# Moving two 128x128 transpositions within each period of a linear-attention and mixture-of-experts kernel

## The chip, the cores and the metric

The kernel runs on one core of one Trainium2 chip, in one launch, all in float32. The metric is the device time of that launch in microseconds (us). Before the change it was 272.86 us, the median of 3 runs (270.9 to 274.46).

## What is computed

16 sequences (batches in the code) of 256 tokens and 128 features pass through one transformer layer. First, linear attention with 16 heads whose feature map is the square of the inner product; then a mixture of 8 experts of which each token keeps only one, the last by number of its two best.

```python
x = x + attention(layernorm(x), Wq, Wk, Wv, Wo)
x = x + moe(layernorm(x), gate_w, gate_b, w1, b1, w2, b2)

# attention, in effect, per head:  A = causal((q k^T / 4) ** 2)
#   o = (A v) / (A.sum(-1) + 1e-5) ; out = concat(o) @ Wo
# moe: softmax(x @ gate_w + gate_b), top 2 of 8 get their score wi as a weight;
for i in range(n_exp):
    h = relu(xf * wi @ w1[i] + b1[i]); y = h @ w2[i] + b2[i]
    out = where(wi > 0, y, out)
```

## The kernel before

Five engines run hand-written queues of instructions that are tied by semaphores. The work has two phases. In the first, attention and routing go batch by batch; in the second, 39 tiles of 128 routed rows go through the experts. The change lies in the first phase alone.

The first phase is a software pipeline over periods p = -1 to 16. In period p, several batches are at different stages: `nxt` = p + 1 is normalised and transposed, `new` = p is projected to queries, keys and values, `core` = p - 1 has its scores made, squared, masked and its first two products with V, `late` = p - 2 has its last two products with V and its division, `tail` = p - 3 has the output projection, the residual and the statistics of the second norm. Every second period also does the routing for a pair of batches: `logits` in even p from 4 on, `choice` in odd p from 5 on.

The scores of a batch are made in four groups of four heads, g = 0 to 3, which all use the same four PSUM banks `sc`. `score_group(b, g)` on TensorE (PE) waits for `square(b, g - 1)` on ScalarE (ACT), since that reads `sc`; `square` (L409) waits for the scores. `mask` on GpSimd (POOL, L539) then clears the upper triangle, and `weigh(b, g)` on PE multiplies by V into the bank `av`. So a period of PE has four stretches, each from one score group to the next. In this text they are called

- stretch A: score group 0, then the output projection (`project_o(tail)`) and the query projection (`project_q(new)`),
- stretch B: score group 1, then `weigh(late, 2)` and `weigh(late, 3)`,
- stretch C: score group 2, then `project_k(new)`, in odd p from 5 on `prefix(choice)` (five small matmuls on the one-hot choice), `project_v(new)`, and before the change `transpose_xn(nxt)`,
- stretch D: score group 3, then `weigh(core, 0)` and `weigh(core, 1)`.

`norm1_apply(b)` on VectorE (DVE, L635) writes the normalised rows `xn[b % 2]` with two instructions, one per 128 tokens, and then a small product `std1` (L638). It raises `xn_ready`. `transpose_xn(b)` turns these two 128x128 blocks into the PSUM bank `p6` (L1034 in the trace). `project_q(new)` writes the same bank, and `copy_q(new)` on ACT (L426) reads it and raises `q_ready`, for which `transpose_xn` waits. After `square(core, 3)`, ACT copies the transposed rows from `p6` to `xnT` (`copy_xnT`, L421), from which the next period's projections read.

DVE's order in a period before the change: `norm1_stats` (even p, for a later pair of batches, L623 and L628), `residual(tail)` (L705, L707) and `norm2_stats(tail)` (L713, L717), in choice periods `route_sum`, `route_score`, `route_onehot` (L771 to L789, of which L786 writes the one-hot choice for `prefix`), then `norm1_apply(nxt)`, `spread(late)` and `divide(late)` (L685 to L701), `part_k(new)` (L673), `gate_x(new)` (L678), in choice periods `route_place` to `route_rows` (L794 to L821), in logits periods `route_logits` to `route_best` (L735 to L759).

POOL's order in a period: masks 0 to 3, with small roots behind mask 0 (odd p) or mask 1 (even p), and, from p = 6 on, `scatter(send)` between mask 2 and mask 3, which issues two indirect DMAs (L567).

All matmuls are recorded under the helper `mm` (L1031), all transpositions under `transpose` (L1034).

Of the kernel before, what the change touches and what calls it, by code (L numbers as in the profile page):

```python
# [7 lines left out]
def after(engine, semaphore, count):  # L8

    if not (isinstance(count, int) and count <= 0):  # L10
        engine.wait_ge(semaphore, count)


def attention_moe_kernel(nc, x, Wq, Wk, Wv, Wo, gate_w, gate_b, w1, b1, w2, b2, out):
# [8 lines left out]
    P = 128  # L23
    NTK = L // P
# [51 lines left out]
    with ctx:  # L76
        def sb(name, shape, dt=fp32):
            return ctx.enter_context(nc.sbuf_tensor(name, shape, dt))

        def sem(name):  # L80
            return ctx.enter_context(nc.semaphore(name))
# [41 lines left out]
        xn = [sb(f"xn{i}", [P, NTK, D]) for i in range(2)]  # L123
# [64 lines left out]
        av, p5, p6, p7 = [ctx.enter_context(nc.psum_tensor(n, [P, 512], fp32)) for n in ("av", "p5", "p6", "p7")]  # L188
# [24 lines left out]
        xn_ready = sem("xn_ready")  # L213
        tn_done = sem("tn_done")
# [3 lines left out]
        q_ready = sem("q_ready")  # L218
# [58 lines left out]
        def pair_of(p, lag):  # L277

            return (p - lag) // PAIR if 0 <= p - lag < NB and (p - lag) % PAIR == 0 else None

        def ln1_count(b):

            return b + 1 if b < PAIR else b // PAIR + PAIR
# [334 lines left out]
        def _(dve):  # L618
# [12 lines left out]
            def norm1_apply(b):  # L631
                dve.wait_ge(ln1_rstd, ln1_count(b))
                after(dve, tn_done, b - 1)
                for j in range(NTK):
                    ins = nc.vector.tensor_scalar(xn[b % 2][:, j, :], rows[:, b, j, 0:D], mv1[:, b, j, 0:1],  # L635
                                                  rstd1[:, b, j:j + 1], ALU.subtract, ALU.mult)
                ins.then_inc(xn_ready, 1)
                nc.vector.tensor_tensor(std1[:, b, :], ve1[:, b, :], rstd1[:, b, :], ALU.mult)  # L638
# [24 lines left out]
            for i in range(2):  # L663
                for r in range(2):
                    last = nc.vector.memset(v_ext[i][:, :, r, :, SUB * r + HD:SUB * r + HD + 1], 1.0)
# [182 lines left out]
            def first_counts(parts):  # L848

                ntile, step = parts[0:2]  # L850
                dve.wait_ge(counts_read, EARLY)
                dve.wait_ge(q_ready, NB)
                tabled(nc.vector.tensor_scalar(ntile_i[:, :], base[0:1, :], 1.0 / P, REGION / P + whole(False),
                                               ALU.mult, ALU.add))
                tabled(nc.vector.tensor_copy(ntile, ntile_i[:, :]))
                nc.vector.tensor_scalar(step, ntile, -float(P), float(REGION), ALU.mult, ALU.add)
# [56 lines left out]
            for p in PERIODS:  # L913
                if p == NB:
                    first_counts(first)
                    tiles_before(first)
                    tiles_passed(first)
                    tiles_packed(first)
                    table_done(first, 0, tile_row)
                new, late, tail, nxt = of(p, 0), of(p, LATE), of(p, TAIL), of(p, -1)  # L920
                stats, logits, choice = pair_of(p, -4), pair_of(p, LOGITS), pair_of(p, CHOICE)
                if stats is not None and p > 0:
                    norm1_stats((PAIR * stats, PAIR * stats + 1), ln1_count(PAIR * stats))
                if tail is not None:
                    residual(tail)
                    norm2_stats(tail)
                if choice is not None:
                    route_sum(choice)
                    route_score(choice)
                    route_onehot(choice)  # L930
                if nxt is not None and nxt > 0:
                    norm1_apply(nxt)
                if late is not None:
                    spread(late)
                    divide(late)
                if p == NB:
                    first_left(first)
                if new is not None:
                    part_k(new)
                    gate_x(new)  # L940
                if p == 0:
                    norm1_stats((2, 3), ln1_count(2))
                    norm1_stats((4, 5), ln1_count(4))
                if choice is not None:
                    route_place(choice)
                    route_taken(choice)
                    route_rows(choice)
                if logits is not None:
                    if logits == 0:
                        dve.wait_ge(bias_in, 16)  # L950
                    route_logits(logits)
                    route_ahead(logits)
                    route_best(logits)
# [75 lines left out]
        def _(pe):  # L1029
# [3 lines left out]
            def transpose(o, i):  # L1033
                return nc.tensor.transpose(o, i, ident[:, :])  # L1034

            def score_group(b, g):


                if g == 0:
                    pe.wait_ge(q_ready, b + 1)  # L1040
                if g < 2:
                    pe.wait_ge(k_ready[g], b + 1)
                after(pe, squared, GROUPS * b + g)
                q, k, at = q_sb[b % 2], k_sb[b % 2][g % 2], (g // 2) * L
                for c in range(GH):
                    strip = slice(STRIP * c, STRIP * (c + 1))
                    mm(sc[:, c, P:SW], k[strip, at:at + P], q[strip, at:at + L])
                for c in range(GH):
                    strip = slice(STRIP * c, STRIP * (c + 1))
                    last = mm(sc[:, c, 0:P], k[strip, at + P:at + L], q[strip, at + P:at + L])  # L1050
                last.then_inc(scored, 1)

            def weigh(b, g):
                gg, r = g // 2, g % 2
                pe.wait_ge(masked, GROUPS * b + g + 1)
                if g == 0:
                    pe.wait_ge(v_ready, b + 1)
                    after(pe, u_ready, b)
                    if b == 0:
                        pe.wait_ge(gate_made, 3)  # L1060
                v, half = v_ext[b % 2], gg * L
                for c in range(GH):
                    mm(av[STRIP * c:STRIP * (c + 1), half:half + L], v[:, 0, r, GH * gg + c, :],
                       scores[g][:, c, 1:3, :], start=r == 0, stop=False)
                for c in range(GH):
                    last = mm(av[STRIP * c:STRIP * (c + 1), half + P:half + L], v[:, 1, r, GH * gg + c, :],
                              scores[g][:, c, 0, :], start=False, stop=r == 1)
                last.then_inc(av_done, 1)

            def transpose_xn(b):  # L1070
                pe.wait_ge(xn_ready, b + 1)
                after(pe, q_ready, b)
                for j in range(NTK):
                    last = transpose(p6[:, j * P:(j + 1) * P], xn[b % 2][:, j, :])
                last.then_inc(tn_done, 1)

            def project_q(b):
                pe.wait_ge(xnT_ready, b + 1)
# [49 lines left out]


            pe.wait_ge(dve_const, 2)  # L1130
            transpose_xn(0)
            pe.wait_ge(wk_in, 16)
            pe.wait_ge(xnT_ready, 1)
            project_k(0)
# [4 lines left out]
            for p in PERIODS:  # L1139
                new, core, late, tail = of(p, 0), of(p, CORE), of(p, LATE), of(p, TAIL)  # L1140
                nxt, choice = of(p, -1), pair_of(p, CHOICE)
                if core is not None:
                    score_group(core, 0)
                if core == 0:
                    gate_output()
                    project_v(0)
                if tail is not None:
                    project_o(tail)
                if new is not None and new > 0:
                    project_q(new)  # L1150
                if core is not None:
                    score_group(core, 1)
                if late is not None:
                    weigh(late, 2)
                    weigh(late, 3)
                if core is not None:
                    score_group(core, 2)
                if new is not None and new > 0:
                    project_k(new)
                if choice is not None:  # L1160
                    prefix(choice)
                if new is not None and new > 0:
                    project_v(new)
                if nxt is not None and nxt > 0:
                    transpose_xn(nxt)
                if core is not None:
                    score_group(core, 3)
                    weigh(core, 0)
                    weigh(core, 1)

# [82 lines left out]
```

## Time and profile before

| | |
|---|---|
| time, median of 3 runs | 272.86 us |
| time of the profiled execution | 272.37 us |
| its span, first to last instruction | 270.3 us |
| PE busy | 243.0 us (90%) |
| PE loading weights (overlaps PE) | 197.7 us (73%) |
| DVE busy | 197.7 us (73%) |
| ACT busy | 169.6 us (63%) |
| POOL busy | 165.8 us (61%) |
| mean granted clock of PE | 0.993 |

A busy share is an average over the two phases. The periods with scores run from 11.6 to about 177 us of the span, the experts' tiles behind. "PEld" is the loading of the stationary operand; a float32 matmul shows as two records of it and two of the matmul. The ends of matmul records are modelled, so the starts of loads are the better marks. A bracket behind a row tells how long the engine stood idle before it and what ended that.

### The profile page before, as it was taken

To read this page: it belongs to the slowest core of one execution; us is meant where nothing else is said; L and a number is where in the kernel's file an instruction comes from. 1 tells how busy PE (TensorE), PEld (TensorE's weight loads), DVE (VectorE), ACT (ScalarE), POOL (GpSimd) and SP (SyncE) were. 2 spreads that over 40 slices of the span, in tenths; PEclk is the share of its full clock that TensorE was granted. 3 is DMA by queue.
4 is the path that set the end of the run, shared out by engine and by line. 5 is a ranking of instruction groups with operands and counts; after the bars stand their busy time and mean duration, and the time that the engine had idled before them with its cause. 6 is when DMAs were issued, how large, how long until landed. Compare 5 with 4: busy or idle time off the path is not lost.

```text
span 270.3 us, 8979 instructions
## 1 busy us (share of the span) xinstructions
PE 243.0 (90%) x3045; PEld 197.7 (73%) x3045; DVE 197.7 (73%) x710; ACT 169.6 (63%) x313; POOL 165.8 (61%) x190
## 2 busy tenths in 40 slices
PE   0978999999999999999999999677998999999993
PEld 0765776777777777777767766446988999999993
DVE  5364476887799899899799798797888555555562
ACT  2477677677777767767767777544555556565550
POOL 7065463754777787786766667850577775454454
PEclk9999999999999999999999999997999999999999
DMA  3589999999920000000000000457566479876400
GB/s 94 160 271 335 361 361 353 356 358 359 355 72 20 2 22 21 2 24 22 2 20 24 2 22 20 123 140 176 178 177 169 124 214 307 198 203 169 148 29 9
DMA packets 31692, 40.57 MB, mean 150 GB/s; under 512 B 3442, under 2 KB 24468, under 8 KB 31648
## 3 DMA queue, kind: packets, MB, share of 16 engines
q1 hardware_dynamic: 29376, 35.76, 43.6%
q0 software_dynamic: 2272, 4.25, 4.6%
q8 instruction: 25, 0.41, 0.7%
q14 instruction: 19, 0.16, 0.2%
HBM read 17.98 MB, written 22.48 MB: 150 GB/s over the span
## 4 chain that ended last, share of the span: by engine, by line
PE 68%; ACT 17%; POOL 5%; issue 4%; DVE 4%; ACTq 0%; DVEq 0%; POOLq 0%
PE sc L1031 33%; PE p L1031 25%; ACT scores L409 17%; PE av L1031 7%; PE p L1034 3%; POOL expert_rows L567 2%; POOL scores L539 1%; POOL out L580 1%; DVE gap L748 0%; DVE scaled L735 0%; POOL rstd L556 0%; DVE logit L737 0%; ACT hT L489 0%; DVE shifted L741 0%; POOL rstd L548 0%
## 5 line engine op out<-in xcount | busy, mean ns | idle before, releaser
L409 ACT ACTIVATE scores<-sc 128x1536 f32<-128x1536 f32 x64 | 92.9, 1451 | 45.2 <-PE sc L1031 45.2
L539 POOL TENSOR_SCALAR_AFFINE_SELECT scores<-scores 128x1024 f32<-128x1024 f32 x64 | 71.2, 1114 | 43.0 <-ACT scores L409 42.4
L1031 PE MATMUL sc<-q_sb,k_sb 32*128 32x256 f32 (+1 forms) x1024 | 59.8, 347 | 11.6 <-ACT scores L409 8.1
L1031 PEld LDWEIGHTS sc<-q_sb,k_sb 32*128 32x128 f32 x1024 | 47.8, 184 | 28.7 <-issue 16.9
L580 POOL DMA_INDIRECT out<-y_sb,xr x39 | 38.4, 983 | 27.4 <-DVE y_sb L972 22.2
L1031 PE MATMUL av<-scores,v_ext 128*32 128x256 f32 (+1 forms) x1024 | 48.7, 329 | 1.3 <-POOL scores L539 1.1
L489 ACT ACTIVATE hT<-sc,b_sb 128x128 f32<-128x128 f32 x78 | 24.5, 364 | 35.9 <-PE sc L1031 35.9
L1031 PE MATMUL sc<-xwT,w_t 128*128 128x128 f32 x312 | 42.3, 279 | 0.0
L1031 PEld LDWEIGHTS av<-scores,v_ext 128*32 128x32 f32 x1024 | 28.6, 109 | 16.7 <-POOL scores L539 1.6
L960 DVE TENSOR_SCALAR hT<-sc,b_sb 128x128 f32<-128x128 f32 x78 | 23.9, 347 | 22.9 <-PE sc L1031 20.5
L567 POOL DMA_INDIRECT expert_rows<-rows,slot_i x32 | 32.8, 1024 | 10.3 <-issue 7.7
L1031 PEld LDWEIGHTS sc<-xwT,w_t 128*128 128x128 f32 x312 | 38.8, 196 | 0.0
L1031 PE MATMUL av<-w_sb,hT 128*128 x160 | 22.8, 285 | 1.4 <-ACT hT L489 1.2
L1031 PEld LDWEIGHTS av<-w_sb,hT 128*128 128x128 f32 x160 | 19.4, 191 | 4.0 <-issue 3.3
L1031 PE MATMUL p<-w_sb,hT 128*128 x152 | 21.0, 281 | 0.9 <-ACT hT L489 0.8
L482 ACT ACTIVATE xw<-xr 128x128 f32<-128x128 f32 x39 | 19.9, 510 | 1.9 <-DMA xr<-expert_rows 1.9
L1031 PEld LDWEIGHTS p<-w_sb,hT 128*128 128x128 f32 x152 | 18.4, 191 | 2.3 <-issue 1.8
L1031 PE MATMUL p<-xnT,wk_sb 128*128 128x256 f32 x64 | 19.0, 421 | 0.6 <-ACT xnT L421 0.6
L685 DVE STREAM_TRANSPOSE u_sb<-av 128x512 f32<-128x512 f32 x16 | 11.4, 713 | 10.0 <-PE av L1031 10.0
L673 DVE TENSOR_SCALAR k_sb<-p,parity 128x512 f32<-128x512 f32 x16 | 11.8, 740 | 7.6 <-ACT k_sb L432 7.6
L1031 PE MATMUL p<-xnT,wq_sb 128*128 128x256 f32 x64 | 17.3, 395 | 0.0
L635 DVE TENSOR_SCALAR xn<-rows,mv,rstd 128x128 f32<-128x128 f32 x32 | 15.9, 539 | 0.4 <-POOL rstd L548 0.3
(133 smaller groups left out, 322.8 us busy)
## 6 DMA issues: line engine op xcount, KB each, us to landing
expert_rows<-pad_rows SPq DMA_DIRECT2D x11, 1572.0 KB, 18.3
w_t<-in_L_ffn_w SPq DMA_DIRECT2D x39, 256.0 KB
xr<-expert_rows SPq DMA_DIRECT2D x39, 65.5 KB, 2.8
rows<-in_L_attn_hidden_states SPq DMA_DIRECT2D x16, 128.0 KB, 2.6
out<-y_sb,xr POOLq DMA_INDIRECT x39, 3.1
b_sb<-in_L_ffn_b SPq DMA_DIRECT2D x1, 512.0 KB, 5.6
expert_rows<-rows,slot_i POOLq DMA_INDIRECT x32, 2.5
wk_sb<-in_L_attn_Wk SPq DMA_DIRECT2D x1, 128.0 KB, 2.2
```

Source lines behind the costliest of these rows:

```text
L409: nc.scalar.activation(scores[g][:, :, :, :].rearrange("p c a t -> p c (a t)"), sc[:, :, 0:SW], ACT.Square, scale=Q_SCALE).then_inc(square ...
L482: nc.scalar.activation(xw[t % 2][:, :], xr[t % XR][:, 0:D], ACT.Identity, bias=xr[t % XR][:, MEAN:MEAN + 1], scale=xr[t % XR][:, FACTOR:FA ...
L489: ins = nc.scalar.activation(hT[t % 2][:, c * P:(c + 1) * P], up_bank[t % 2][0][:, c * P:(c + 1) * P], ACT.Relu, bias=b1_sb[:, bass.ds(e * ...
L539: nc.gpsimd.affine_select(out=scores[g][:, :, 0:2, :], in_=scores[g][:, :, 0:2, :], compare_op=ALU.is_ge, fill=0.0, base=0, pattern=[[0, G ...
L567: nc.gpsimd.indirect_dma_start(out=region, out_offset=bass.IndirectOffsetOnAxis(ap=slot_i[:, b, j:j + 1], axis=0), in_=rows[:, b, j, :], i ...
L580: nc.gpsimd.indirect_dma_start(out=out.rearrange("b l d -> (b l) d"), out_offset=bass.IndirectOffsetOnAxis(ap=xr[t % XR][:, IDCOL:IDCOL + ...
L635: ins = nc.vector.tensor_scalar(xn[b % 2][:, j, :], rows[:, b, j, 0:D], mv1[:, b, j, 0:1], rstd1[:, b, j:j + 1], ALU.subtract, ALU.mult)
L673: nc.vector.tensor_scalar(k_sb[b % 2][1][:, :], p5[:, :], parity[:, 1:2], None, ALU.mult).then_inc(k_ready[1], 1)
L685: nc.vector.transpose(u_sb[:, :, :, :, :].rearrange("p n g r w -> p g n (r w)"), av[:, :].rearrange("p (g n w) -> p g n w", g=NG, w=STRIP) ...
L960: ins = nc.vector.tensor_scalar(hT[t % 2][:, c * P:(c + 1) * P], up_bank[t % 2][1][:, at:at + P], b1_sb[:, bass.ds(e * FC + c, 1)], 0.0, A ...
L1031: return nc.tensor.matmul(o, lhsT=l, rhs=r, start=start, stop=stop)
L1034: return nc.tensor.transpose(o, i, ident[:, :])
```

## The change

On PE, `transpose_xn` takes one block j at a time. Block 0 of batch `nxt` goes behind score group 1, in front of `weigh(late, 2)` (stretch B), together with the two waits; block 1 goes behind score group 3, in front of `weigh(core, 0)` (stretch D), and raises `tn_done`. Both leave stretch C. On DVE, `norm1_apply(nxt)` goes to the head of the period. ACT and POOL are left as they are.

```diff
@@ DVE, loop over periods
                 new, late, tail, nxt = of(p, 0), of(p, LATE), of(p, TAIL), of(p, -1)
                 stats, logits, choice = pair_of(p, -4), pair_of(p, LOGITS), pair_of(p, CHOICE)
+                if nxt is not None and nxt > 0:
+                    norm1_apply(nxt)
                 if stats is not None and p > 0:
                     norm1_stats((PAIR * stats, PAIR * stats + 1), ln1_count(PAIR * stats))
                 if tail is not None:
@@
                     route_sum(choice)
                     route_score(choice)
                     route_onehot(choice)
-                if nxt is not None and nxt > 0:
-                    norm1_apply(nxt)
                 if late is not None:
                     spread(late)
                     divide(late)
@@ PE
-            def transpose_xn(b):
-                pe.wait_ge(xn_ready, b + 1)
-                after(pe, q_ready, b)
-                for j in range(NTK):
-                    last = transpose(p6[:, j * P:(j + 1) * P], xn[b % 2][:, j, :])
-                last.then_inc(tn_done, 1)
+            def transpose_xn(b, j):
+                if j == 0:
+                    pe.wait_ge(xn_ready, b + 1)
+                    after(pe, q_ready, b)
+                ins = transpose(p6[:, j * P:(j + 1) * P], xn[b % 2][:, j, :])
+                if j == NTK - 1:
+                    ins.then_inc(tn_done, 1)
@@
             pe.wait_ge(dve_const, 2)
-            transpose_xn(0)
+            for j in range(NTK):
+                transpose_xn(0, j)
@@ PE, loop over periods
                 if core is not None:
                     score_group(core, 1)
+                if nxt is not None and nxt > 0:
+                    transpose_xn(nxt, 0)
                 if late is not None:
                     weigh(late, 2)
                     weigh(late, 3)
@@
                 if new is not None and new > 0:
                     project_v(new)
-                if nxt is not None and nxt > 0:
-                    transpose_xn(nxt)
                 if core is not None:
                     score_group(core, 3)
+                if nxt is not None and nxt > 0:
+                    transpose_xn(nxt, 1)
+                if core is not None:
                     weigh(core, 0)
                     weigh(core, 1)
```

## Rows read from the trace of the kernel before

**Rows 1.** The page: busy time and share of the span, by engine
```profile
PE 243.0 (90%) x3045; PEld 197.7 (73%) x3045; DVE 197.7 (73%) x710; ACT 169.6 (63%) x313; POOL 165.8 (61%) x190
```

**Rows 2.** Chain of waits in order of time (start, us, what), stretch C of period 9
```profile
99.44 0.94 PE sc L1031 x16
100.37 1.74 PE p L1031 x13
```

**Rows 3.** Timeline (start, us, what, [idle before]), period 8, stretches C and D
```profile
89.15 0.74 PEld L1031 LDWEIGHTS sc<-q_sb,k_sb 32*128 32x128 f32 x16 [0.39 <-ACT scores L409]
...
90.16 1.45 ACT L409 ACTIVATE scores<-sc 128x1536 f32<-128x1536 f32 x1 [1.05 <-PE sc L1031]
...
90.77 0.64 PEld L1031 LDWEIGHTS p<-wv_sb,xnT 128*128 128x128 f32 x4
...
91.33 0.26 PEld L1034 LDWEIGHTS p<-ident,xn 128*128 128x128 f32 x2
...
91.76 0.74 PEld L1031 LDWEIGHTS sc<-q_sb,k_sb 32*128 32x128 f32 x16 [0.17 <-ACT scores L409]
...
94.33 0.77 PEld L1031 LDWEIGHTS sc<-q_sb,k_sb 32*128 32x128 f32 x16 [0.46 <-issue]
```

**Rows 4.** Timeline, weight loads of period 9, a choice period, stretches B and C
```profile
97.81 1.24 PEld L1031 LDWEIGHTS av<-scores,v_ext 128*32 128x32 f32 x32
...
101.06 0.10 PEld L1031 LDWEIGHTS p<-onehot,before 128*128 128x128 bf16 x1
...
101.38 0.53 PEld L1031 LDWEIGHTS p<-wv_sb,xnT 128*128 128x128 f32 x4
...
101.83 0.26 PEld L1034 LDWEIGHTS p<-ident,xn 128*128 128x128 f32 x2
...
102.26 0.74 PEld L1031 LDWEIGHTS sc<-q_sb,k_sb 32*128 32x128 f32 x16 [0.17 <-issue]
```

**Rows 5.** Timeline, weight loads of periods 15 and 16, which hold no transposition
```profile
161.79 0.74 PEld L1031 LDWEIGHTS sc<-q_sb,k_sb 32*128 32x128 f32 x16 [0.39 <-ACT scores L409]
...
163.73 0.53 PEld L1031 LDWEIGHTS p<-wv_sb,xnT 128*128 128x128 f32 x4
...
164.39 0.74 PEld L1031 LDWEIGHTS sc<-q_sb,k_sb 32*128 32x128 f32 x16
...
172.07 0.74 PEld L1031 LDWEIGHTS sc<-q_sb,k_sb 32*128 32x128 f32 x16 [0.39 <-ACT scores L409]
...
174.58 0.74 PEld L1031 LDWEIGHTS sc<-q_sb,k_sb 32*128 32x128 f32 x16 [1.76 <-ACT scores L409]
```

**Rows 6.** Groups by line and shape, PE, 84.07 to 166 us (count | us, mean ns)
```profile
L1034 PE MATMUL p<-ident,xn 128*128 128x128 f32 x14 | 2.7, 273 | 0.0
```

**Rows 7.** Timeline, DVE and POOL (and ACT's copy_q), period 9
```profile
95.15 1.52 DVE L759 SCALAR_TENSOR_TENSOR best<-rank,number 128x32 f32<-128x32 f32 x1
...
96.85 0.59 ACT L426 COPY q_sb<-p 128x512 f32<-128x512 f32 x1
96.87 1.10 POOL L539 TENSOR_SCALAR_AFFINE_SELECT scores<-scores 128x1024 f32<-128x1024 f32 x1 [0.25 <-ACT scores L409]
...
99.01 0.19 DVE L786 TENSOR_TENSOR onehot<-key,chosen 128x32 bf16<-128x32 f32 x1
...
99.34 1.39 DVE L635 TENSOR_SCALAR xn<-rows,mv,rstd 128x128 f32<-128x128 f32 x2
...
99.46 1.19 POOL L539 TENSOR_SCALAR_AFFINE_SELECT scores<-scores 128x1024 f32<-128x1024 f32 x1 [0.16 <-ACT scores L409]
```

**Rows 8.** Timeline, DVE and POOL at the head of period 8
```profile
86.08 0.15 DVE L821 SCALAR_TENSOR_TENSOR slot_i<-chosen,taken 128x4 int32<-128x4 f32 x1
...
86.58 1.10 POOL L539 TENSOR_SCALAR_AFFINE_SELECT scores<-scores 128x1024 f32<-128x1024 f32 x1 [0.65 <-ACT scores L409]
...
88.54 0.57 DVE L635 TENSOR_SCALAR xn<-rows,mv,rstd 128x128 f32<-128x128 f32 x2
```

**Rows 9.** Timeline, DVE at the head of period 5
```profile
54.49 0.42 DVE L705 TENSOR_TENSOR rows<-p,rows 128x256 f32<-128x256 f32 x1 [0.44 <-PE p L1031]
```

## The prediction, made from the kernel before

> **What bounds the kernel now.** I read the page's busy shares first. PE is busy 90% of the span [rows 1], which makes PE the suspect, but a share says nothing of a stretch. The chain of waits, in order of time, shows which work ends last: through the whole first phase it alternates between one square on ACT (1.46 us) and score groups on PE, and in a period its only long stay on PE besides the scores is in stretches A and C. In a choice period stretch C has a piece of 1.74 us in 13 matmuls [rows 2], where other periods have 1.52 us in 8 (the prefix's five are the difference). Then I took the timeline of two neighbouring periods and measured from score group to score group by the starts of PE's weight loads, since those aren't modelled.
>
> Stretch C, from group 2 to group 3: 2.61 us in period 8 (89.15 to 91.76) [rows 3], 2.82 us in period 9 (99.44 to 102.26) [rows 2, 4]. Stretch B is 2.52 us, stretches A and D 2.57 to 2.6. In each stretch one loop of ACT and PE is the floor: scores, 1.00 us later the square, 1.45 us of it, 0.05 us or more to the next group. Period 16, with nothing but the scores in stretch C, shows the floor: 172.07 to 174.58, 2.51 us [rows 5]. Stretches B and D have idle time of the weight loader in front of the next group: 0.39 and 0.46 us [rows 3]. They wait for ACT. In stretch C the loader comes from the transpositions and rests 0.17 us, in the even period as in the odd one [rows 3, 4]. I read that as the handover from one kind of load to the next: in period 9 the square starts 1.00 us behind the group, so it has ended at 99.44 + 1.00 + 1.45 = 101.89, and the rest is still 0.17. So C is bound by PE in both kinds, by 0.3 us in choice periods and barely in the others, where the square ends at 90.16 + 1.45 = 91.61 and the last load of a transposition at 91.33 + 0.26 = 91.59 [rows 3].
>
> **What leaves stretch C.** Two transpositions per period, in periods 1 to 14: 28 loads and 28 matmuls of L1034. Their price comes from period 15, which has keys, prefix and values in stretch C and no transposition: 161.79 to 164.39 is 2.60 us, against 2.82 in period 9 [rows 2, 4, 5]. From the start of the values' loads to the next group it is 0.66 us there (163.73 to 164.39) and 0.88 in period 9 (101.38 to 102.26). Both give 0.22 us. Periods 5, 7, 9, 11 and 13 are of this kind (each 2.82 us long): 5 x 0.22 = 1.10 us.
>
> In the other nine the square becomes the bound once the transpositions go. The values' loads end at 90.77 + 0.64 = 91.41, plus 0.13 (the rest in period 15, 163.73 + 0.53 = 164.26 to 164.39) gives 91.54, but the square ends at 91.61 and the quickest handover seen is 0.05 us (period 16's 2.51 less 1.01, from 89.15 to 90.16 in period 8, and 1.45). So group 3 could start at 91.66 and not 91.76: 0.10 us, and not more, since 2.51 us is the floor. If the 0.15 us behind that square is ACT's own, it is nothing. I take 0.10, as the trace's nearest row (period 16) bears it out, and keep 0 for the range: 9 x 0.10 = 0.90 us. Period 0 has no scores, and nothing there is on the path.
>
> **What stretches B and D take on.** One transposition each. No row shows one between a score group and a weighing. Its price is at least 0.11 us (half of 0.22) and at most the 0.27 us that a single matmul record of it lasts [rows 6]. Stretch B can hide 0.39 us less a handover of 0.13 to 0.17, so 0.22 to 0.26; stretch D 0.29 to 0.33 [rows 3]. The low price is hidden in both, the high one sticks out by 0.01 to 0.05 in B. Should a transposition between two groups of small tiles cost as much as both do in C with their rest (91.33 to 91.76, 0.43 us), B would lengthen by up to 0.2 and D by up to 0.14, 14 times: 4.8 us. I take nothing, because a load of 0.13 us is what the neighbouring row shows, and keep the high end for the range. ACT's copy of the transposed rows comes behind square 3, over 1 us after transposition 1 is issued, so it isn't late. The wait for `q_ready` is met: `copy_q` ends at 96.85 + 0.59 = 97.44 [rows 7] and the transposition would be due at 97.81 [rows 4]. Everything in B is queued behind this wait: both weighings of `late`, hence DVE's `spread`, and score group 2, hence squares 2 and 3. `spread` runs 0.1 to 0.2 later where it now starts at once; DVE has 0.58 us idle before `part_k` in period 8 that covers it. No DMA is moved, and SP's and POOL's queues keep their order.
>
> **What moving the normalisation does.** The rows must be ready 0.1 us before the first weighing's load, which is at 97.81 in period 9 and, as far ahead of group 2 (1.63 us), at 87.52 in period 8 [rows 2 to 4]. The two instructions take 0.57 us when nothing hinders them [rows 8]. In period 9 they took 1.39 us, beside a mask of 1.19 instead of 1.10 us: the first started ahead of the mask and held it up by about 0.1, the second stood until the mask had ended at 100.65 and ended 0.08 later, at 100.73 [rows 7]. So a mask that has begun shuts these instructions out to its end. The Trainium skill, in "SBUF — State Buffer", section "Who interferes with whom", states this as an exclusive lock on a port pair that DVE and GpSimd share, held for the whole instruction by whichever issued first. The trace agrees, with 1.39 against 0.57 us; the rule by itself speaks against placing the normalisation beside mask 0.
>
> In period 9 DVE comes free at 95.15 + 1.52 = 96.67, and mask 0 starts at 96.87 [rows 7]. The first new instruction runs from 96.7 to about 97.0, the mask takes its turn at 97.0 and ends near 98.07, the second instruction ends at 98.15. The transposition then starts at 98.2 instead of 97.81, the weighings' loads run 98.35 to 99.59, and group 2 starts at about 99.74 where it started at 99.44: a loss of 0.30 us (0.15 if the handover is quicker, 0.5 if the full 0.27 us counts and the handover is longer). Periods 7, 9, 11 and 13 are alike; 4 x 0.30 = 1.20 us. In these, DVE's residual and routing come about 1.5 us later too. The one-hot choice, now there at 99.20 [rows 7], would come at 100.7 if free, and up to 101.3 if mask 1 shuts out its two-input instructions. Prefix would then want it at 101.06 + 0.30 = 101.36, so this just about holds; I count it at nothing and keep 0.1 per period.
>
> In period 8 DVE is free at 86.08 + 0.15 = 86.23, the second instruction would start at about 86.5, before mask 0 at 86.58 [rows 8], and the rows are ready at 86.8 against 87.52: no loss. In periods 1 to 6 DVE has no scatter before it and is idle ahead of the residual, 0.44 us in period 5 [rows 9], so the rows are early and nothing is lost.
>
> **The sum.** -1.10 - 0.90 + 1.20 = -0.8 us. Against the profiled execution's 272.37 us (span 270.3 and 2.1 around it) this gives 271.6. That execution lies 0.5 under the median of the runs shown, 272.86, which is what the change is compared with, so I forecast 272.86 - 0.8 = 272.1 us. A change of 2% (5.5 us) is about what a measurement of this kernel can tell from none; this is far inside.
>
> **The rivals.** (1) *The whole gain.* The second normalisation slips in ahead of mask 0 in the odd periods as well, and no stall arises: -2.0 us, 270.9. For it: DVE is free 0.2 us before the mask. Against: one instruction takes 0.28 of that. Chance 0.17.
>
> (2) *Slower: mask 0 overtakes both normalisations.* DVE's freedom at the head of a period hangs on mask 3, which stands behind mask 2 and two scatters in POOL's queue, while mask 0 hangs on the score loop. If stretch C shrinks by 0.2, mask 0 comes 0.2 earlier against DVE. It decides from the point where mask 0 starts before DVE is free: 0.20 us earlier in odd, 0.35 in even periods [rows 7, 8]; from 0.1 earlier, the even ones already lose the second instruction. Then the rows are ready one instruction after the mask, at 97.97 + 0.07 + 0.28 = 98.3, and group 2 is 0.5 late in each of the periods 7 to 14: 8 x 0.5 - 2.0 = +2.0 us, 274.9. For it: the margins are as small as the gain. Against: a stall in B moves the masks back again. Chance 0.25.
>
> (3) *The transpositions don't fit under B and D*, at the high price above: +4.8 - 2.0 + 1.2 = +4.0 us, 276.9. Against: the loader's idle 0.39 and 0.46 us. Chance 0.06.
>
> (4) *Nothing in the nine plain periods*: ACT's 0.15 us stays behind square 2, so the sum is -1.10 + 1.20 = +0.1, 273.0. Chance 0.12.
>
> My forecast has the remaining 0.40. The range 270.6 to 275.0 takes in (1), (2) and (4) and leaves out (3) and the edges of chance in the runs. Faster by over 2% would need 5.5 us where all that leaves C is 2.0: 0.01. Slower by over 2% needs (3) and (2) together: 0.04. Within 2%: 0.95.
>
> **What would show it.** Stretch C at 2.60 us in choice periods and 2.51 in the others shows the gain; 2.60 in all shows (4). Weight loads of L1034 directly behind the scores in B with no idle in front of them in periods 1 to 6, and about 0.35 us idle in 7, 9, 11 and 13 ended by DVE L635, with that line at about 1.4 us for the pair, shows the stall. L635 blocked in the even periods from 8 on shows (2). Stretches B and D lengthened in periods 1 to 6 show (3). I'd be wrong altogether if the prefix waited long for L786, or if the scatter's phase moved so that the next batch's rows were late in every period.

## The result: 2.35% slower

The changed kernel takes 279.16 us (median of 10 runs, 276.92 to 281.14) against 272.80 of the kernel before in the same comparison (10 runs): 6.4 us more, a ratio of 1.0235 with a 95% interval of 1.0192 to 1.0278. So it is slower, and whether by more than 2% the interval leaves open. I had forecast 272.1 us, slightly faster, and a range that ended at 275.0; the time lies above that range.

The page of the changed kernel (time of this execution 277.5 us, span 275.8) first: busy time by engine, then the granted clock in 40 slices, then the chain by engine.

```profile
PE 248.6 (90%) x3045; PEld 200.6 (73%) x3045; DVE 201.1 (73%) x710; ACT 169.9 (62%) x313; POOL 165.4 (60%) x190
...
PEclk9977999999999999999999999998899999999999
...
PE 58%; DVE 24%; issue 6%; ACT 6%; POOL 5%; DVEq 0%; POOLq 0%; ACTq 0%
```

The same last two rows in the page of the kernel before:

```profile
PEclk9999999999999999999999999997999999999999
...
PE 68%; ACT 17%; POOL 5%; issue 4%; DVE 4%; ACTq 0%; DVEq 0%; POOLq 0%
```

Against [rows 1] the busy shares say nothing: PE is at 90% in both. The clock has a hole in slices 3 and 4 (14 to 28 us) that was not there before, and DVE now holds 24% of the chain that ended last, where it held 4%. To see where the time went I took the distance from score group to score group, by the starts of their weight loads in both timelines. These are my subtractions, in us. The periods up to 14 that are not shown are like one of the last four shown, but for period 6 after the change, whose stretch A has 2.74 us; period 15, which holds no transposition, lasts 10.28 us in both.

```
                        before                      after
                    A    B    C    D   period   A    B    C    D   period
period 1           2.61 2.51 2.60 2.57 10.29   2.62 4.96 4.50 2.67 14.75
period 3 (plain)   2.58 2.53 2.61 2.56 10.28   2.59 2.59 2.51 2.57 10.26
period 5 (choice)  2.59 2.52 2.82 2.57 10.50   2.58 2.60 2.61 2.57 10.36
period 8 (plain)   2.59 2.52 2.61 2.57 10.29   2.59 2.88 2.51 2.57 10.55
period 9 (choice)  2.58 2.53 2.82 2.57 10.50   2.58 3.14 2.61 2.57 10.90
```

From group 0 of period 1 to group 0 of period 16 the changed kernel needs 162.05 us, the kernel before 155.35: 6.70 more. It splits into period 1: +4.46; periods 2 to 5: -0.24; period 6: +0.13; periods 7, 9, 11 and 13: +1.60; periods 8, 10 and 12: +0.78; periods 14 and 15: -0.03. Behind that the profiled execution recovers 1.3 us. So the whole loss arises in the pipeline, two thirds of it in one period, and outside period 1 stretch C gives just what was forecast.

**Period 1.** Before, these rows stood in its timeline:

```profile
14.22 0.74 PEld L1031 LDWEIGHTS sc<-q_sb,k_sb 32*128 32x128 f32 x16 [0.33 <-issue]
...
16.26 1.03 POOL L548 TENSOR_TENSOR rstd<-ve,minus_half 128x4 f32<-128x4 f32 x1
...
17.33 1.39 DVE L635 TENSOR_SCALAR xn<-rows,mv,rstd 128x128 f32<-128x128 f32 x2 [0.30 <-POOL rstd L548]
...
18.91 0.26 PEld L1034 LDWEIGHTS p<-ident,xn 128*128 128x128 f32 x2
```

and after the change:

```profile
17.37 1.39 DVE L635 TENSOR_SCALAR xn<-rows,mv,rstd 128x128 f32<-128x128 f32 x2 [0.30 <-POOL rstd L548]
...
18.81 0.18 PEld L1034 LDWEIGHTS p<-ident,xn 128*128 128x128 f32 x1 [3.81 <-DVE xn L635]
...
19.22 1.37 PEld L1031 LDWEIGHTS sc<-q_sb,k_sb 32*128 32x128 f32 x16 [0.22 <-issue]
...
20.81 1.35 PEld L1031 LDWEIGHTS p<-xnT,wk_sb 128*128 128x128 f32 x4 [0.23 <-issue]
...
23.72 0.83 PEld L1031 LDWEIGHTS sc<-q_sb,k_sb 32*128 32x128 f32 x16 [0.25 <-issue]
```

Batch 2's normalisation ends at 18.7 us in both. It waits for GpSimd's root, which waits for statistics that DVE makes only after period 0's bookkeeping; no order within DVE's period moves it. Before, the transposition wanted these rows at 18.9. In its new place it wants them at 15.1, and PE stands still for 3.8 us. Behind the wait the same 16 loads take 1.37 us where they take 0.74 otherwise. The stretches by time (the columns of busy time are PE, PEld, DVE, ACT, POOL, then PEclk, the DMA share and GB/s) show why:

```profile
15.10:18.80 3.70, 0.10 (x4) 0.00 (x0) 3.33 (x18) 1.45 (x1) 2.64 (x5) 0.77 0.86 253
18.80:19.20 0.40, 0.39 (x1) 0.18 (x1) 0.03 (x1) 0.00 (x0) 0.40 (x1) 0.50 0.96 364
19.20:21.00 1.80, 1.80 (x18) 1.41 (x18) 0.00 (x0) 0.05 (x1) 1.64 (x2) 0.50 1.04 378
21.00:23.00 2.00, 2.00 (x6) 1.64 (x7) 0.00 (x0) 1.48 (x2) 0.53 (x1) 0.50 1.05 380
```

PE did nothing from 15.2 to 18.8, its granted clock fell to 0.50 (1.2 GHz) meanwhile and was still there at 23: stretch C lasts 4.50 us. Of the 4.46 us, 2.45 fall in B, 1.90 in C and 0.10 in D; how much of it is the clock's doing, the filler below shows.

**Periods 7 to 13.** Period 8 after the change (answers to [rows 8]):

```profile
91.07 0.15 DVE L821 SCALAR_TENSOR_TENSOR slot_i<-chosen,taken 128x4 int32<-128x4 f32 x1
91.14 1.40 DVE L635 TENSOR_SCALAR xn<-rows,mv,rstd 128x128 f32<-128x128 f32 x2
...
91.36 1.10 POOL L539 TENSOR_SCALAR_AFFINE_SELECT scores<-scores 128x1024 f32<-128x1024 f32 x1 [0.43 <-ACT scores L409]
...
92.59 0.14 PEld L1034 LDWEIGHTS p<-ident,xn 128*128 128x128 f32 x1 [0.41 <-DVE xn L635]
...
92.85 1.24 PEld L1031 LDWEIGHTS av<-scores,v_ext 128*32 128x32 f32 x32
...
94.28 0.74 PEld L1031 LDWEIGHTS sc<-q_sb,k_sb 32*128 32x128 f32 x16 [0.20 <-issue]
```

From DVE coming free to the start of mask 0 there are 0.14 us, where there were 0.35 before (86.23 to 86.58): the mask comes between the two instructions, and the second ends with it. Period 9 (answers to [rows 4, 7]):

```profile
100.64 2.36 POOL L539 TENSOR_SCALAR_AFFINE_SELECT scores<-scores 128x1024 f32<-128x1024 f32 x2
...
101.84 1.49 DVE L635 TENSOR_SCALAR xn<-rows,mv,rstd 128x128 f32<-128x128 f32 x2
...
103.39 0.14 PEld L1034 LDWEIGHTS p<-ident,xn 128*128 128x128 f32 x1 [0.67 <-DVE xn L635]
...
103.65 1.24 PEld L1031 LDWEIGHTS av<-scores,v_ext 128*32 128x32 f32 x32
...
105.08 0.53 PEld L1031 LDWEIGHTS sc<-q_sb,k_sb 32*128 32x128 f32 x12 [0.20 <-issue]
```

Here masks 3 and 0 show as one row (100.64 to 103.00). Seen from 101.8 and 101.82 on, the first normalisation and mask 0 have rows of their own:

```profile
101.84 1.24 DVE L635 TENSOR_SCALAR xn<-rows,mv,rstd 128x128 f32<-128x128 f32 x1
...
101.90 1.10 POOL L539 TENSOR_SCALAR_AFFINE_SELECT scores<-scores 128x1024 f32<-128x1024 f32 x1
```

The record of the first normalisation begins 0.06 us ahead of mask 0's, and yet it ends only behind it; the second follows and ends at 103.33. PE's wait is 0.67 us of loader time, and B lasts 3.14 us. By the waits of 26 to 174 us there are seven of them, one per period from 7 to 13:

```profile
PEld p L1034 <- DVE xn L635: 3.9, 7, 0.7
```

### The profile page after: what moved, and what is told of

Same layout as the page of the kernel before. It is cut to its first block, busy times and chain, and to the rows that moved or that the text cites. A ratio compares the mean times of both kernels' runs of the same rounds, so it can differ in the third digit from the quotient of the medians.

```text
span 275.8 us, 8974 instructions
## 1 busy us (share of the span) xinstructions
PE 248.6 (90%) x3045; PEld 200.6 (73%) x3045; DVE 201.1 (73%) x710; ACT 169.9 (62%) x313; POOL 165.4 (60%) x190
## 4 chain that ended last, share of the span: by engine, by line
PE 58%; DVE 24%; issue 6%; ACT 6%; POOL 5%; DVEq 0%; POOLq 0%; ACTq 0%
PE sc L1031 24%; PE av L1031 16%; PE p L1031 14%; DVE xn L635 4%; ACT scores L409 4%; PE p L1034 4%; DVE best L759 2%; DVE k_sb L673 2%; POOL expert_rows L567 2%; DVE rows L815 2%; DVE o_sb L696 1%; ACT k_sb L432 1%; DVE gap L748 1%; DVE u_sb L685 1%; POOL scores L539 1%
## 5 line engine op out<-in xcount | busy, mean ns | idle before, releaser
L1031 PE MATMUL sc<-q_sb,k_sb 32*128 32x256 f32 (+1 forms) x1024 | 60.8, 350 | 5.6 <-ACT scores L409 3.4
L1031 PEld LDWEIGHTS sc<-q_sb,k_sb 32*128 32x128 f32 x1024 | 48.5, 186 | 21.7 <-issue 14.3
L1034 PE MATMUL p<-ident,xn 128*128 128x128 f32 x32 | 10.4, 337 | 12.4 <-DVE xn L635 11.9
L1031 PE MATMUL p<-xnT,wk_sb 128*128 128x256 f32 x64 | 19.9, 438 | 0.6 <-ACT xnT L421 0.6
```

The source lines that it names most:

```text
L1031: return nc.tensor.matmul(o, lhsT=l, rhs=r, start=start, stop=stop)
```

## Experiments

Each run was timed beside runs of the kernel before on the same chip, whose median there was 272.9 to 273.1 us; the ratio is what to compare.

**Period 1 undone.** The changed kernel, but batch 2's blocks stay in stretch C.

```diff
-                if nxt is not None and nxt > 0:
+                if nxt is not None and nxt > 0 and nxt != 2:
                     transpose_xn(nxt, 0)
...
+                if nxt == 2:
+                    transpose_xn(nxt, 0)
+                    transpose_xn(nxt, 1)
                 if core is not None:
                     score_group(core, 3)
-                if nxt is not None and nxt > 0:
+                if nxt is not None and nxt > 0 and nxt != 2:
                     transpose_xn(nxt, 1)
```

> The changed kernel with one thing undone: in period 1 alone, batch 2's two transpositions go back behind the values (stretch C). Theory S (start-up): in the changed kernel's trace stretches B and C of period 1 last 4.96 and 4.50 us against 2.51 and 2.60, because the transposition waits 3.81 us for DVE L635 and PE then runs at half its granted clock; so this must give back 4.2 to 4.6 us of the loss of 6.4: 274.6 to 275.0, with no stretch of period 1 over 2.7 us and a granted clock of 1.0 throughout the periods. Rival F: the blocked normalisations of periods 7 to 13 are most of the loss and period 1's delay is swallowed later, by DMA waits or the routing at the end: then under 2 us come back, 277 or more.

275.08 us, ratio 1.0080 (1.0039 to 1.0120), so 4.2 us of the 6.4 are gone (ratios 1.0235 and 1.0080), as theory S has it, and not the under 2 of rival F. Period 1 lasts 10.29 us, as before, in its timeline without a wait:

```profile
17.36 0.73 PEld L1031 LDWEIGHTS p<-xnT,wk_sb 128*128 128x128 f32 x4
18.12 0.64 PEld L1031 LDWEIGHTS p<-wv_sb,xnT 128*128 128x128 f32 x4
18.68 0.26 PEld L1034 LDWEIGHTS p<-ident,xn 128*128 128x128 f32 x2
19.10 0.74 PEld L1031 LDWEIGHTS sc<-q_sb,k_sb 32*128 32x128 f32 x16 [0.17 <-ACT scores L409]
```

Stretch B of period 9 stays at 3.14 us, and from group 0 of period 1 to that of period 16 are 157.54 us, 2.2 more than before. Theory S holds. The rest of the loss is the seven waits (B is longer than before by 0.61 us in three of them and by 0.37 in four) and some 0.4 us of pauses in period 6, less what stretch C gains.

**The clock by itself.** The changed kernel with work for PE during its wait in period 1.

```diff
+                if p == 1:
+                    pe.wait_ge(gate_made, 3)
+                    for _ in range(16):
+                        mm(av[:, 0:P], ident[:, :], ident[:, :])
                 if nxt is not None and nxt > 0:
                     transpose_xn(nxt, 0)
```

> The changed kernel with 16 unneeded 128x128 float32 matmuls on the identity (into the bank av, which is overwritten later) put in front of the transposition of period 1, in the 3.8 us in which PE waits for the normalised rows; nothing else changed and nothing left out. Theory K (of the 4.5 us lost in period 1, the part in stretch C is the clock that fell during the idle wait): PE keeps a granted clock of 1.0, stretch C of period 1 falls from 4.50 to 2.5 or 2.6 us while B stays at 4.9 to 5.1, and the time falls by 1.7 to 2.2 us, to 277.0 to 277.5. Rival R (PE in stretch C of period 1 waits for something else that came late with it, ACT, DVE or a load): C stays near 4.5 us and the time is unchanged or longer.

276.36 us, ratio 1.0137 (1.0094 to 1.0180). Its timeline in period 1:

```profile
15.21 3.65 PEld L1031 LDWEIGHTS av<-ident 128*128 128x128 f32 x32
...
18.90 0.14 PEld L1034 LDWEIGHTS p<-ident,xn 128*128 128x128 f32 x1
...
19.16 0.74 PEld L1031 LDWEIGHTS sc<-q_sb,k_sb 32*128 32x128 f32 x16
...
20.02 0.73 PEld L1031 LDWEIGHTS p<-xnT,wk_sb 128*128 128x128 f32 x4
...
21.66 0.74 PEld L1031 LDWEIGHTS sc<-q_sb,k_sb 32*128 32x128 f32 x16 [0.25 <-ACT scores L409]
```

and its stretches by time:

```profile
15.00:19.30 4.30, 4.30 (x49) 4.02 (x45) 3.54 (x18) 1.52 (x2) 3.06 (x5) 1.00 0.84 252
19.30:22.00 2.70, 2.65 (x31) 2.20 (x35) 0.00 (x0) 1.84 (x2) 1.95 (x3) 1.00 1.04 375
```

The clock stays at 1.00, the 16 loads take 0.74 us again, C lasts 2.50 us instead of 4.50, while B is still 4.81 (4.96 without the filler), a little under what was expected. The whole of period 1 lasts 12.50 us instead of 14.75. So 2.25 us of the 4.46 are the low clock's, 0.15 of them already in B, and 2.21 are the wait itself. Useless work makes the kernel faster, since it keeps the clock up. Theory K is shown. The time fell by more than the 1.7 to 2.2 us expected, by 2.7 as the ratios have it; the two intervals of 0.4% each leave room for that.

**Mask 0 shortened.** The changed kernel, with mask 0 on one head of four.

```diff
-                nc.gpsimd.affine_select(out=scores[g][:, :, 0:2, :], in_=scores[g][:, :, 0:2, :],
+                some = 1 if g == 0 else GH
+                nc.gpsimd.affine_select(out=scores[g][:, 0:some, 0:2, :], in_=scores[g][:, 0:some, 0:2, :],
                                         compare_op=ALU.is_ge, fill=0.0, base=0,
-                                        pattern=[[0, GH], [0, 2], [1, P]], channel_multiplier=-1).then_inc(masked, 1)
+                                        pattern=[[0, some], [0, 2], [1, P]], channel_multiplier=-1).then_inc(masked, 1)
```

> The changed kernel, but mask 0 (group 0 of each batch) clears only one of its four heads' score blocks, so it takes GpSimd about 0.3 us and not 1.10; the other three heads of group 0 are left unmasked, all else is computed. Theory L (mask 0 shuts DVE's normalisation out until it ends): with a mask of 0.3 us the rows are there in time, stretch B in periods 7 to 13 falls from 3.14 and 2.88 to 2.59 to 2.75 us, and the time falls by 1.4 to 3.0 us (7 stretches of 0.29 or 0.55 us: 4 x 0.55 + 3 x 0.29 = 3.1 at most), to 276.2 to 277.8. Rival P (DVE is only late, by its own queue or by waiting for GpSimd's scatters and mask 3): B stays at 3.14 and 2.88 and the time moves by less than 0.5. Period 1 keeps its 4.96 and 4.50.

274.26 us, ratio 1.0062 (1.0015 to 1.0110). In its timeline of period 9 (lines numbered one higher by the added one):

```profile
101.18 0.81 DVE L636 TENSOR_SCALAR xn<-rows,mv,rstd 128x128 f32<-128x128 f32 x2
...
101.25 0.41 POOL L540 TENSOR_SCALAR_AFFINE_SELECT scores<-scores 128x256 f32<-128x256 f32 x1 [0.16 <-ACT scores L409]
...
102.19 0.14 PEld L1035 LDWEIGHTS p<-ident,xn 128*128 128x128 f32 x1
```

The pair takes 0.81 us and not 1.49, PE doesn't wait, and B lasts 2.59 or 2.60 us in all periods from 2 to 14. Theory L is shown: it is the length of mask 0 that decides, since DVE's own queue and the scatters are as they were, and the normalisation begins 2.5 us behind score group 0 of period 9 in both kernels. The gain by the ratios, some 4.7 us, is more than the 3.1 that the seven stretches hold; period 1 took another course in this profile (14.17 us instead of 14.75), and a difference of about 1 us stays unexplained within the intervals.

**One edit at a time.** First the DVE edit alone, on the kernel before.

```diff
+                if nxt is not None and nxt > 0:
+                    norm1_apply(nxt)
                 if stats is not None and p > 0:
...
-                if nxt is not None and nxt > 0:
-                    norm1_apply(nxt)
```

> The kernel before with the DVE edit alone (the normalisation first in a period), transpositions unmoved in stretch C. Theory S: the normalisation's wait is then on no path, stretches B stay at 2.52 us; only the prefix of periods 7 to 13 may wait 0.1 to 0.3 us for the later one-hot choice: 272.8 to 274.0. Rival D: the DVE order itself carries the loss, by holding up the residual and the choice: 275 or more.

273.57 us, ratio 1.0047 (1.0000 to 1.0095): by the trace 1.0 us is lost up to group 0 of period 16. B stays at 2.52 but in period 5; in the choice periods from 7 on C grows from 2.82 to 2.90, and in three of them D from 2.57 to 2.65. That makes some 0.55 us; the rest are pauses of PE in periods 5 and 6 for which no cause is shown. Its timeline of period 9:

```profile
100.59 0.70 DVE L779 TENSOR_TENSOR score<-expo,rsum 128x32 f32<-128x32 f32 x1
...
102.02 0.10 PEld L1031 LDWEIGHTS p<-onehot,before 128*128 128x128 bf16 x1 [0.31 <-DVE onehot L786]
```

The routing comes later and now runs under mask 1, and L779, with two inputs in SBUF, takes 0.70 instead of about 0.19 us. So the one-hot choice is 0.3 us late for the prefix. In the changed kernel this isn't seen, since PE itself is late there.

Then the PE edit alone: the changed kernel with `norm1_apply` back behind `route_onehot`.

```diff
-                if nxt is not None and nxt > 0:
-                    norm1_apply(nxt)
                 if stats is not None and p > 0:
...
+                if nxt is not None and nxt > 0:
+                    norm1_apply(nxt)
                 if late is not None:
```

> The changed kernel with the DVE edit undone: block 0 in stretch B, the normalisation where it was. Worked out from the trace before: the rows come at 100.7 in period 9 where PE wants them at 97.8, at 89.1 against 87.5 in period 8, at 36.2 against 35.7 in period 3. Theory S: about 4.5 for period 1, 3 to 4 in periods 2 to 6 together, 3 in each of 7, 9, 11, 13 and 1.6 in 8, 10, 12: some 20 us more than before, 290 to 297. Rival: PE catches up in stretches C and D, and it stays under 284.

302.01 us in two executions, ratio 1.109 (1.101 to 1.117), more than expected. In its timeline of period 9, and in its stretches by time:

```profile
114.29 0.18 PEld L1034 LDWEIGHTS p<-ident,xn 128*128 128x128 f32 x1 [3.27 <-DVE xn L635]
...
117.42 1.37 PEld L1031 LDWEIGHTS sc<-q_sb,k_sb 32*128 32x128 f32 x16 [0.38 <-issue]
```
```profile
114.20:117.40 3.20, 3.11 (x33) 1.57 (x33) 0.11 (x2) 0.00 (x0) 0.00 (x0) 0.50 0.03 5
```

B of period 9 lasts 7.17 us, and not the 5.4 that the expected 2.9 us of wait would make. The wait is 3.27 us of loader time, and behind it the granted clock is 0.50 here as well, which my expectation had left out. The DVE edit is needed once the transposition stands in B; it isn't what makes B good.

**The waits taken away otherwise.** The changed kernel with period 1 undone and, from batch 3 on, the rows normalised a period ahead.

```diff
-                if nxt is not None and nxt > 0:
+                if nxt == 1 or nxt == 2:
                     norm1_apply(nxt)
...
                 if new is not None:
                     part_k(new)
                     gate_x(new)
+                if 1 <= p < NB - 2:
+                    norm1_apply(p + 2)
```

> The changed kernel with both losses taken away: period 1's transpositions back in stretch C, and from batch 3 on the rows normalised one period earlier on DVE, behind the values' bookkeeping (gate_x), so that they are ready long before stretch B. Theory: no wait for L635 anywhere; stretch B 2.59 us in all periods from 2 on (the 0.07 us of one transposition that sticks out), C 2.51 and 2.60. Against before that is -0.03 in each plain period and -0.15 in each choice period, -1.0 us: 271.5 to 272.3. Rival: the 0.6 us more on DVE ahead of its routing work, beside mask 2 and mask 3, holds up part_k, the choice or the residual, and the time is 273 or more.

273.36 us, ratio 1.0028 (0.9978 to 1.0078): no difference that can be told, and a time above the expected 271.5 to 272.3, where the rival had put it. The rival's reason doesn't show, though. The stretches are as expected from period 7 on: B 2.59 or 2.60, C 2.50 or 2.60, periods 7 to 14 together 82.40 us against 83.14 before. But this profile also has a slow stretch A in period 1 (4.30 us) and pauses of PE in periods 5 and 6 of 0.2 to 0.5 us that no semaphore explains. So the waits are gone, and the expected 1.0 us stays unproven.

**Only stretch D.** Both blocks behind score group 3, DVE as before:

```diff
-                if nxt is not None and nxt > 0:
-                    transpose_xn(nxt)
                 if core is not None:
                     score_group(core, 3)
+                if nxt is not None and nxt > 0:
+                    transpose_xn(nxt, 0)
+                    transpose_xn(nxt, 1)
+                if core is not None:
                     weigh(core, 0)
                     weigh(core, 1)
```

> The kernel before with both blocks moved to stretch D, behind score group 3, and DVE's order as before. It prices a transposition where two stand. In the changed kernel's periods without a wait, one in stretch B made 2.52 into 2.59 us, with a load-to-load distance of 0.26 and 0.20 us from the last weighing to the next group; one in D stayed free (2.57). Worked out for two in D: 0.88 + 0.26 + 0.13 + 1.24 + 0.20 = 2.71, 0.14 over; C becomes 2.51 and 2.60: +0.04 in each of nine plain periods, -0.08 in each of five choice periods, within 0.5 us of before: 272.4 to 273.4. Rival: the second one costs nothing, as both pipeline, D stays at 2.57 to 2.6 and the whole 2.0 us comes in: 271.0.

272.57 us, ratio 0.9980 (0.9942 to 1.0018). D lasts 2.67 and not 2.57, C 2.50 and 2.60. In its timeline of period 8:

```profile
94.89 0.20 PEld L1034 LDWEIGHTS p<-ident,xn 128*128 128x128 f32 x2
95.27 1.24 PEld L1031 LDWEIGHTS av<-scores,v_ext 128*32 128x32 f32 x32 [0.17 <-POOL scores L539]
...
96.70 0.20 PEld L1031 LDWEIGHTS sc<-q_sb,k_sb 32*128 32x128 f32 x4 [0.20 <-issue]
```

Two transpositions take 0.38 us from load to load, one takes 0.26 (92.59 to 92.85 in the changed kernel). And last, one block moved only, block 0 left in C and block 1 put in D:

```diff
-                if nxt is not None and nxt > 0:
-                    transpose_xn(nxt)
+                if nxt is not None and nxt > 0:
+                    transpose_xn(nxt, 0)
                 if core is not None:
                     score_group(core, 3)
+                if nxt is not None and nxt > 0:
+                    transpose_xn(nxt, 1)
+                if core is not None:
                     weigh(core, 0)
```

> The kernel before with one block alone moved: block 0 stays in stretch C, block 1 goes behind score group 3 (stretch D), DVE's order as before. In the changed kernel stretch D stayed at 2.57 us with one transposition in it, so that one is free there. Theory S: stretch C becomes 2.71 in the five choice periods and 2.51 to 2.55 in the nine others, no stall anywhere: -0.5 to -1.4 us, 271.4 to 272.4. Rival: what shortens C is the removal of both only, and C stays at 2.60 or 2.82: no difference.

271.84 us, ratio 0.9979 (0.9947 to 1.0011). As the interval includes 1, it was run a second time:

> The kernel with one block alone moved to stretch D, once more, to narrow its interval. In its first profile periods 2 to 14 last 10.19 or 10.39 us where before they last 10.28 or 10.50, some 1.4 us less in all; its start differed (stretch A of period 1 lasted 4.58 and not 2.61 us), which in four of nine profiled executions of various kernels came and went. If the periods' saving reaches the end: ratio 0.995, 0.991 to 0.999, about 271.7 us. If the saving is given back behind the last period, or the start is slower for this kernel by its own doing: a ratio of 1.000 or more.

271.92 us, ratio 0.9982 (0.9953 to 1.0012). In this profile every period from 1 to 14 is shorter than before, plain ones 10.18 to 10.20 us against 10.28 or 10.29, choice ones 10.39 or 10.40 against 10.50 (C 2.50 and 2.71, D 2.57 or 2.58, B 2.52); group 0 of period 1 to group 0 of period 16 takes 153.92 us against 155.35. That is 1.4 us by the trace and 0.5 to 0.6 us by the ratios of both comparisons, and neither interval excludes no difference. By the trace it gains the most of the kernels here; by the time it can't be told from the kernel before, nor from the one with both blocks in D (0.9980).

## Why the prediction was wrong

**The step that failed first** is the sentence on periods 1 to 6: that DVE "is idle ahead of the residual, 0.44 us in period 5, so the rows are early and nothing is lost". I took one row of period 5 and let it stand for six periods. For 2 to 6 it holds (B has no wait there). For period 1 it is false, and the row that says so was in the trace before: L635 starts at 17.33 us, and a transposition due at 15.1 can't have its result. I had put this period's wait at nothing; it cost 4.46 us. Undoing period 1 alone gave back 4.2 us.

**The clock** was missing from the reasoning altogether: 2.25 of those 4.46 us are not the wait but what the idle time did to PE's clock, shown by the filler.

**The stall behind mask 0** was the right mechanism and too small a size. I put 0.30 us on each of four choice periods, with the first of the two instructions getting through ahead of the mask, as it did in period 9 of the kernel before beside mask 1, where its record begins 0.12 us ahead [rows 7]. Measured against before, B is 0.61 us longer there, and the plain periods 8, 10 and 12, which I counted at nothing, lose 0.36 in B. The step that failed is that I set DVE's lead over mask 0 at the 0.20 and 0.35 us of the trace before, although my own gain in stretch C moves the mask forward against DVE by what the period ahead gives up. A plain period follows a choice one, which gives up 0.21 us: it keeps 0.14 of its 0.35, and the second instruction is lost. A choice period follows a plain one, which gives up 0.10: from DVE coming free (L759 ends at 101.81) to mask 0 (101.90) there are 0.09 us left of 0.19, and both instructions are lost.

That is the outcome of the rival "mask 0 overtakes both normalisations" in the choice periods, and of its half form in the plain ones. Its condition was not met: it wanted mask 0 to come 0.20 us earlier in the choice periods, so ahead of DVE, and it came 0.10 earlier, still behind it. A short lead is not enough. In all the traces here a normalisation whose record begins at most 0.08 us ahead of a mask's stands until that mask has ended, and one that begins 0.10 us or more ahead gets through. I had given the rival 0.25. Its price was right for the choice periods (0.5 forecast beyond the 0.07 below) and too high for the plain ones; period 14 was free. Without period 1 the trace has +2.2 us where that rival said +2.0, and part of this agreement is luck: it counted eight stalls of 0.5 us, and there are seven smaller ones and the 0.07 us of each transposition in B.

**The gain in stretch C** was right: 2.82 to 2.60 or 2.61 us in choice periods (0.22 forecast), 2.61 to 2.51 in the others (0.10 forecast). The rival that gave the plain periods nothing falls.

**The transposition's price in B** was slightly low. It takes 0.26 us from load to load, and the handover behind the weighings is 0.20, so B becomes 0.88 + 0.26 + 1.24 + 0.20 = 2.58, measured 2.59 or 2.60 against 2.52: 0.07 us in each period, a term I had put at nothing. In D it was free, as forecast. The rival that the transpositions don't fit by a wide margin (0.2 and 0.14 us) falls.

**The late one-hot choice** was counted at nothing and is nothing in the changed kernel; it shows only where PE is on time (DVE edit alone, 0.31 us of wait).

The Trainium skill, in "SBUF — State Buffer", section "Who interferes with whom", says that whichever of DVE and GpSimd issues first gets the shared ports for the whole instruction and the other fully blocks. The lengths agree: 1.49 us for the pair beside a full mask 0, 0.81 beside a short one. The starts of the records don't tell who holds them, though: in period 9 DVE's begins 0.06 us ahead, and DVE stood.

## What to carry to other kernels

A transfer of work to an earlier place in a pipelined loop has to be checked against the time at which its input exists in the first period, not only in a steady one: search the trace before for the producer's row there. Work out the phases again after the gain you expect: if a queue moves forward by what you save, everything it competes with is met at another moment. And moving the smallest piece into the widest slack (one block into D) kept 1.4 of the hoped-for 2.0 us by the trace without a new wait, though the times don't prove a gain.

## What was not expected of the hardware

An idle wait of 3.8 us on PE cost 2.25 us more by the fallen clock, and 16 unneeded matmuls in the wait won that back.

In four of the eleven profiled executions stretch A of period 1, at 12 to 16 us, lasted 4.3 to 4.6 us instead of 2.6. In the first one of the one-block kernel its rows are

```profile
11.99 1.37 PEld L1031 LDWEIGHTS sc<-q_sb,k_sb 32*128 32x128 f32 x16 [0.33 <-issue]
...
16.57 0.74 PEld L1031 LDWEIGHTS sc<-q_sb,k_sb 32*128 32x128 f32 x16 [0.33 <-issue]
```

The rows by time put the granted clock at 1.00 there, but the trace holds no record of the clock for that time. Its first record begins at 15.7 to 16.4 us in these four and at 9.8 to 11.4 us in the other seven, and in these four a load of 128x128 takes 0.34 us up to that moment and the 16 score loads take 0.74 us behind it. So this is most likely the lower level of the clock, held some 5 us longer at the start. It belongs to the execution and not to the kernel: of the one-block kernel one profile has 4.57 us and 273.46 us in all, the other 2.61 and 271.55. Why it differs stays open.

Pauses of PE of 0.1 to 0.5 us in periods 4 to 6 (the +0.13 us of period 6 above is one) stay open as well. The kernel before and both profiles of the one-block kernel have none, so it is not shown whether they belong to the execution or to the kernel.
